# A pair's softmax normaliser kept in PSUM, its outputs scaled by VectorE, and a value product issued one step later

## Chip, core and metric

The kernel runs on one core of a Trainium2 chip. The metric is device time in microseconds, from the execution's start to its end. "TensorE" is the matmul engine, "VectorE" and "ScalarE" the two elementwise engines that can read PSUM (the matmul results' memory), "GpSimd" the fourth engine, which works on SBUF (the main on-chip memory) here, and "SP" the queue that issues most DMAs. In rows they are PE (with PEld for its weight loads), DVE, ACT, POOL and SP.

## What is computed

A transformer block for 8 batches: gated cross-attention of 512 latents on 1024 context rows with 16 heads of 64, then a routed mixture of 64 experts plus a shared one. The change touches the attention alone:

```
k  = apply_rope(ctx @ Wk);  q = lat @ Wq;  v = ctx @ Wv
attn = einsum('bhnd,bhsd->bhns', q, k) * DHEAD ** -0.5
attn = softmax(clip(attn, -11.0, 11.0), axis=-1)
out  = einsum('bhns,bhsd->bhnd', attn, v)
x    = x + tanh(g_xattn[0]) * (out @ Wo + bo)
x    = x + tanh(g_ffn[0]) * ffn(layernorm(x))      # routed experts
```

## The kernel before

`attention` handles the 16 heads as 8 pairs per batch. A pair has 8 steps, `c` = 0 to 7, one for each tile of 128 context rows. `p` is the pair's number in its batch (0 to 7), `g` its number overall, `m` is `p % 4`. The work of three neighbouring pairs overlaps: in iteration `g` the kernel projects keys, queries and values for pair `g`, attends for pair `g-1`, and finishes pair `g-2` ("tail"). Batches 0 and 1 are written out, batches 2 to 7 are one hardware loop.

Each engine runs a list written by hand, in order, and engines meet through semaphores: `x.wait_ge(s, n)` holds everything behind it on engine `x`.

In a step TensorE first makes the scores of the step's tile for both heads (L904). ScalarE takes the exponential into `e` (L1048, four buffers), GpSimd clips it (L1140), VectorE adds it to `e_sum` (L1288). Two steps later TensorE multiplies it with the values into `ps_o` (L969), which gathers eight tiles, so a pair's value products run from step 2 to step 1 of the next iteration: tile 0 at step 2, tile 1 at step 3. Between scores and value product TensorE does what the step holds: a projection of queries (L955, step 2), of keys (L945, steps 0 and 4), of values (L930, some steps of pairs with `m` 0 and 1), or transposes of the next batch's rows (L882, pair 7 and step 0 of pair 0).

When the last tile is in, at step 1, TensorE adds up `e_sum` over its partitions with a matmul by ones, into `ps_y` (L977, the denominators; `y_flat` is `ps_y` as 128x512). At step 2 the reciprocal is made: ScalarE's Ln of it (L1043) and the exponential of minus that (L1051) give a first value `r_den`; VectorE refines it by one step, (d r - 2) r, in two instructions: d r into `o_n` (L1291), then the rest into `r_den` (L1293). That is minus the reciprocal, and `minus_gate` puts the sign right later. Meanwhile ScalarE copies the unscaled outputs from `ps_o` to `o_raw` (L1041), which frees `ps_o` for tile 0 of the next pair. GpSimd multiplies `o_raw` by `r_den` into `o_n` in two halves, at steps 3 and 4 (L1136, L1142). TensorE projects `o_n` by `Wo` at steps 5 and 7 (L1005), again into `ps_y`, and VectorE adds that to the residual `x1` (L1211).

GpSimd and VectorE also carry the routing of the batch before: GpSimd issues indirect DMAs (L1120) in pairs 1 to 7; VectorE computes ranks and slots. In pairs 2 and 3 TensorE turns the router's normalised rows (`rows_now`, L312 and L320) at step 4.

Of the kernel before, what the change touches and what calls it, by code (L numbers as in the profile page):

```python
# [11 lines left out]
P = 128  # L12
# [694 lines left out]
def attention(nc, pers, rope, ins, wqk_dram, wv_dram, xs_dram, slots_dram, gates_dram, router):  # L707


    with ExitStack() as ctx:  # L710
# [20 lines left out]
        o_raw = sb("o_raw", [P, N])  # L731
# [32 lines left out]
        s_oraw, s_on, s_out, s_add = sem("s_oraw"), sem("s_on"), sem("s_out"), sem("s_add")  # L764

        SUM_READ = [1, 2, 3, 4, 5, 5, 6, 7]
        OUT = {5: 0, 7: 1}
        FINISH = (1, 2, 4, 6, 7)
# [109 lines left out]
        def _(pe):  # L878
# [11 lines left out]
            def step(g, m, c, project, attend, b=None, p=None):  # L890
# [16 lines left out]

                chunk = chunk_at(b, p, c) if project else None
# [51 lines left out]
                if attend if c >= 2 else tail:  # L960
                    tile = (c + 6) % 8
                    buf = (m + 3 if c >= 2 else m + 2) % 4
                    pe.wait_ge(s_clip, 1 + g * 8 + c)
                    if c == 2:
                        pe.wait_ge(s_oraw, g + 1)
                    if m == 2 and c == 1:
                        pe.wait_ge(s_v, 1 + (g // 4 + 1) * 8)
                    for hh in range(2):
                        mm = pe.matmul(ps_o[hh * DH:(hh + 1) * DH, :], v[:, tile, buf, hh * DH:(hh + 1) * DH],  # L969
                                       e[:, tile % 4, hh * N:(hh + 1) * N], start=(tile == 0), stop=(tile == 7))  # L970
                    mm.then_inc(s_pv, 1)
# [23 lines left out]

                if c in OUT and tail:
                    half = OUT[c]
                    pe.wait_ge(s_on, 2 + g * 2 + half + 1)
                    if half == 0:
                        pe.wait_ge(wo_loaded[jj], (g - jj) // 2 * 16 + 16)  # L1000
                    else:
                        pe.wait_ge(s_add, 2 + g * 2 + 1)
                    for i in range(2):
                        t = 2 * half + i
                        mm = pe.matmul(ps_y[:, i, :], o_n[:, t * P:(t + 1) * P], wo[:, jj], start=True, stop=True)  # L1005
                    mm.then_inc(s_out, 1)
# [4 lines left out]
        def _(act):  # L1011
# [16 lines left out]
            def step(g, m, c, project, attend, b=None, p=None):  # L1028
# [9 lines left out]
                if c == 2 and tail:  # L1038
                    act.wait_ge(s_pv, 2 + g * 8 + 2)
                    act.wait_ge(s_on, 2 + g * 2)  # L1040
                    act.activation(o_raw[:], ps_o[:], ACT.Copy).then_inc(s_oraw, 1)  # L1041
                    act.wait_ge(s_den, 1 + g + 1)
                    act.activation(r_den[:], y_flat, ACT.Ln).then_inc(s_log, 1)  # L1043
# [41 lines left out]
        def _(pool):  # L1085
# [10 lines left out]
            for skipped in (s_log, s_seed, s_part, s_rec, s_oraw, s_klo):  # L1096
                pool.sem_inc(skipped, 2)
            for skipped in (s_on, s_out, s_add):
                pool.sem_inc(skipped, 6)
# [23 lines left out]
            def step(g, m, c, project, attend, b=None, p=None):  # L1123
# [9 lines left out]
                if c == 3 and tail:  # L1133
                    pool.wait_ge(s_rec, g + 1)
                    pool.wait_ge(s_oraw, g + 1)
                    pool.tensor_tensor(o_n[:, 0:D], o_raw[:, 0:D], r_den[:, 0:D], ALU.mult).then_inc(s_on, 1)  # L1136
# [4 lines left out]
                if c == 4 and tail:  # L1141
                    pool.tensor_tensor(o_n[:, D:2 * D], o_raw[:, D:2 * D], r_den[:, D:2 * D], ALU.mult).then_inc(s_on, 1)  # L1142
# [15 lines left out]
        def _(dve):  # L1158
# [101 lines left out]
            def step(g, m, c, project, attend, b=None, p=None):  # L1260
# [28 lines left out]
                if c == 2 and tail:  # L1289
                    dve.wait_ge(s_seed, g + 1)  # L1290
                    dve.tensor_tensor(o_n[:], y_flat, r_den[:], ALU.mult).then_inc(s_part, 1)  # L1291
                    dve.wait_ge(s_part, g + 1)
                    dve.scalar_tensor_tensor(out=r_den[:], in0=o_n[:], scalar=2.0, in1=r_den[:],  # L1293
                                             op0=ALU.subtract, op1=ALU.mult).then_inc(s_rec, 1)
                if project and c == 2:
# [641 lines left out]
```

## Time and profile before

| what | value |
|---|---|
| median of 3 runs | 2501.02 us (2499.35 to 2506.37) |
| span of the profiled execution, first to last instruction | 2497.7 us |
| TensorE, matmuls | 2279.6 us busy, 91% |
| VectorE | 2022.6 us, 81% |
| GpSimd | 1733.2 us, 69% |
| ScalarE | 1541.5 us, 62% |
| attention with its pairs | some 75 to 1890 us of the span |

The profiled execution's own time is its span; the time of a run has in addition what lies around the first and last instruction. A busy engine need not be the bound in every stage: which wait ends last is read from the rows of a stage. Busy TensorE time is modelled from starts of pipelined matmuls, so two neighbouring rows can overlap by some hundredths of a microsecond.

### The profile page before, as it was taken

The page shows a single profiled execution, that of the slowest core. Times are in us where ns is not written, and L with a number is a line of the kernel's source. Part 1 is how long each engine was busy: PE and PEld are TensorE (multiplying, and loading weights), DVE is VectorE, ACT ScalarE, POOL GpSimd, SP SyncE. Part 2 cuts the span into 40 slices and gives each one's busy share as a digit, 9 for nine tenths or more (in the row PEclk, how much of TensorE's full clock was granted, in tenths as well). Part 3 has the DMA queues.
Part 4 walks back from the last instruction along what each step waited for, and adds up shares of the span by engine and source line. Part 5 has one row for each costly group of instructions (what it writes and reads, how often), then busy time and mean ns, then how long its engine had stood idle before and what let it go on. Part 6 is the DMA issues. An engine that isn't in the chain of part 4 may idle for free. (4 is left out here: it accounts for less than half of the span.)

```text
span 2497.7 us, 40655 instructions
## 1 busy us (share of the span) xinstructions
PE 2279.6 (91%) x11366; PEld 1272.1 (51%) x11366; DVE 2022.6 (81%) x3507; ACT 1541.5 (62%) x2620; POOL 1733.2 (69%) x1515
## 2 busy tenths in 40 slices
PE   3999999999999999999999999999997989999990
PEld 2444445444444444454444444444443668987770
DVE  4778787988988898888889888988896757788883
ACT  4667666756676666667666766665662337766660
POOL 2777685588868886877798688868874700277776
PEclk9999999999999999999999999999998999999995
DMA  9533443111211111111111121111114447799994
GB/s 343 192 127 123 144 154 123 39 62 47 73 48 60 43 60 62 64 60 52 58 47 60 46 74 47 60 48 62 51 52 158 160 150 259 262 327 316 331 321 131
DMA packets 163057, 305.76 MB, mean 122 GB/s; under 512 B 19763, under 2 KB 99059, under 8 KB 160115
## 3 DMA queue, kind: packets, MB, share of 16 engines
q1 hardware_dynamic: 134706, 235.40, 27.6%
q0 software_dynamic: 24576, 67.14, 8.2%
q8 instruction: 105, 1.72, 0.3%
q14 instruction: 150, 1.22, 0.2%
q10 hardware_dynamic: 3520, 0.27, 0.1%
HBM read 172.99 MB, written 129.76 MB: 121 GB/s over the span
## 5 line engine op out<-in xcount | busy, mean ns | idle before, releaser
L1140 POOL TENSOR_SCALAR e<-e 128x1024 f32<-128x1024 f32 x512 | 707.7, 1382 | 319.2 <-ACT e L1048 265.9
L1048 ACT ACTIVATE e<-scores 128x1024 f32<-128x1024 f32 x512 | 525.0, 1025 | 425.9 <-PE scores L904 382.2
L1288 DVE TENSOR_TENSOR e_sum<-e_sum,e 128x1024 f32<-128x1024 f32 x384 | 590.6, 1538 | 100.6 <-POOL e L1140 100.3
L969 PE MATMUL ps_o<-e,v 128*64 128x512 f32 x2048 | 558.8, 624 | 7.9 <-POOL e L1140 7.9
L904 PE MATMUL scores<-q_t,k_t 64*128 64x512 f32 x3072 | 503.7, 433 | 15.5 <-issue 9.7
L904 PEld LDWEIGHTS scores<-q_t,k_t 64*128 64x128 f32 x3072 | 253.2, 188 | 376.4 <-issue 288.2
L1883 POOL DMA_INDIRECT more<-results_in_blocks,index x256 | 246.7, 964 | 247.3 <-DMA results_in_blocks<-more 165.5
L1066 ACT ACTIVATE k_sw<-ps_k 32x512 f32<-32x512 f32 x512 | 301.7, 589 | 53.9 <-PE ps_k L945 48.5
L1120 POOL DMA_INDIRECT rows_in_blocks<-room,r_index_now x192 | 257.4, 1340 | 48.9 <-issue 47.9
L1132 POOL TENSOR_TENSOR k_c<-k_c,k_sw 128x512 f32<-128x512 f32 x128 | 192.6, 1505 | 46.7 <-DVE k_sw L1273 43.9
L945 PE MATMUL ps_k<-ctx_t,wqk 128*128 128x512 f32 x768 | 215.2, 416 | 1.0 <-DVE ctx_t L1164 0.3
L930 PE MATMUL ps_v<-wv,ctx_t 128*128 128x512 f32 x768 | 212.7, 412 | 2.4 <-ACT v L1059 2.4
L969 PEld LDWEIGHTS ps_o<-e,v 128*64 128x64 f32 x2048 | 102.1, 135 | 190.5 <-issue 157.5
L1800 PE MATMUL ps_out<-down_all,room 128*128 (+1 forms) x640 | 194.0, 385 | 2.3 <-DVE room L1858 1.4
L930 PEld LDWEIGHTS ps_v<-wv,ctx_t 128*128 128x128 f32 x768 | 134.8, 188 | 72.2 <-issue 45.5
L945 PEld LDWEIGHTS ps_k<-ctx_t,wqk 128*128 128x128 f32 x768 | 137.3, 192 | 65.9 <-issue 39.2
L1825 DVE SCALAR_TENSOR_TENSOR x<-more,gate,x 128x256 f32<-128x256 f32 x256 | 123.1, 481 | 50.7 <-DMA more<-results_in_blocks,index 49.5
L1780 PE MATMUL ps_hid<-x_nat,room 128*128 128x128 f32 x1024 | 157.4, 276 | 1.3 <-DVE room L1854 1.2
L1005 PE MATMUL ps_y<-wo,o_n 128*128 128x256 f32 x512 | 148.3, 413 | 11.2 <-DVE x L1211 7.6
L1278 DVE TENSOR_TENSOR k_t<-k_c,k_t 128x512 fp32r<-128x512 f32 x128 | 122.6, 958 | 42.8 <-ACT k_t L1074 42.7
L1005 PEld LDWEIGHTS ps_y<-wo,o_n 128*128 128x128 f32 x512 | 89.3, 195 | 127.7 <-issue 110.3
L1757 ACT ACTIVATE x_nat<-ps_x 128x256 f32<-128x256 f32 x320 | 121.2, 379 | 49.3 <-PE ps_x L1807 45.3
(286 smaller groups left out, 3498.6 us busy)
## 6 DMA issues: line engine op xcount, KB each, us to landing
rows_in_blocks<-room SPq DMA_DIRECT2D x16, 2560.0 KB, 10.7
x_nat<-rows_in_blocks SPq DMA_DIRECT2D x160, 256.0 KB, 5.1
results_in_blocks<-more SPq DMA_DIRECT2D x80, 512.0 KB, 4.1
wqk<-wqk_pairs SPq DMA_DIRECT2D x65, 512.0 KB, 3.5
wv<-wv_quads SPq DMA_DIRECT2D x17, 1024.0 KB, 4.8
x_nat<-in_ctx SPq DMA_DIRECT2D x9, 1024.0 KB, 7.8
wo<-in_L_xattn_Wo SPq DMA_DIRECT2D x66, 128.0 KB, 3.3
down_all<-in_L_ffn_down_w SPq DMA_DIRECT2D x16, 512.0 KB, 6.1
```

The costliest lines, as they stand in the source:

```text
L904: mm = pe.matmul(scores[:, c % 2, hh * N:(hh + 1) * N], k_t[rows, att, kp, c * P:(c + 1) * P], q_t[rows, att, qp, :], start=(part == 0), s ...
L930: mm = pe.matmul(ps_v[:], ctx_t[:, a, cc, tile * P:(tile + 1) * P], wv[:, bb, cc], start=(k == 0), stop=(k == 5))
L945: mm = pe.matmul(ps_k[:], wqk[:, jj, bb, cc, 1], ctx_t[:, a, cc, half * N:(half + 1) * N], start=(k == 0), stop=(k == 5))
L969: mm = pe.matmul(ps_o[hh * DH:(hh + 1) * DH, :], v[:, tile, buf, hh * DH:(hh + 1) * DH], e[:, tile % 4, hh * N:(hh + 1) * N], start=(tile ...
L1005: mm = pe.matmul(ps_y[:, i, :], o_n[:, t * P:(t + 1) * P], wo[:, jj], start=True, stop=True)
L1048: act.activation(e[:, c % 4], scores[:, c % 2], ACT.Exp, scale=SCALE).then_inc(s_exp, 1)
L1066: st = act.activation(k_sw[to], ps_k[of], ACT.Copy)
L1120: pool.indirect_dma_start(xs_dram, bass.IndirectOffsetOnAxis(ap=router.index_now[:, t, k:k + 1], axis=0), router.rows[:, t], None).then_in ...
L1140: pool.tensor_scalar(e[:, c % 4], e[:, c % 4], EXP_HI, EXP_LO, ALU.min, ALU.max).then_inc(s_clip, 1)
L1288: dve.tensor_tensor(total, e[:, 0] if c == 2 else total, e[:, tile % 4], ALU.add).then_inc(s_sum, 1)
L1800: pe.matmul(ps_y[:, i % 4, 0:D], act_g[:, i % 4], w, start=True, stop=True).then_inc(s_dn, 1)
L1883: pool.indirect_dma_start(land[:, k], None, y_dram[0:blocks_of(b, k) * P, :], bass.IndirectOffsetOnAxis(ap=at, axis=0)).then_inc(y_in[k], 16)
```

## The change

VectorE's first multiply writes its product back to `ps_y` and no longer to `o_n`, so `o_n` is free. ScalarE's copy to `o_raw` and GpSimd's two multiplies are gone. VectorE multiplies `ps_o` by `r_den` into `o_n` itself, in one 128x512 instruction. As `ps_o` is read later, the first value product of a pair (tile 0) is issued at step 3, after that step's scores and just ahead of tile 1's, and waits for VectorE's multiply.

```
         SUM_READ = [1, 2, 3, 4, 5, 5, 6, 7]
         OUT = {5: 0, 7: 1}
+        VALUES = {2: (), 3: (2, 3)}
...
+                def values():
+                    for late in (() if not (attend if c >= 2 else tail) else VALUES.get(c, (c,))):
+                        tile = (late + 6) % 8
+                        buf = (m + 3 if c >= 2 else m + 2) % 4
+                        pe.wait_ge(s_clip, 1 + g * 8 + late)
+                        if late == 2:
+                            pe.wait_ge(s_on, g + 1)
...
+                if c == 3:
+                    values()
...
-                    if c == 2:
-                        pe.wait_ge(s_oraw, g + 1)
...
+                if c != 3:
+                    values()
...
-                    pe.wait_ge(s_on, 2 + g * 2 + half + 1)
+                    pe.wait_ge(s_on, g + 1)
...
                 if c == 2 and tail:
-                    act.wait_ge(s_pv, 2 + g * 8 + 2)
-                    act.wait_ge(s_on, 2 + g * 2)
-                    act.activation(o_raw[:], ps_o[:], ACT.Copy).then_inc(s_oraw, 1)
+                    act.wait_ge(s_on, g)
                     act.wait_ge(s_den, 1 + g + 1)
...
-                if c == 3 and tail:
-                    pool.wait_ge(s_rec, g + 1)
-                    pool.wait_ge(s_oraw, g + 1)
-                    pool.tensor_tensor(o_n[:, 0:D], o_raw[:, 0:D], r_den[:, 0:D], ALU.mult).then_inc(s_on, 1)
...
-                if c == 4 and tail:
-                    pool.tensor_tensor(o_n[:, D:2 * D], o_raw[:, D:2 * D], r_den[:, D:2 * D], ALU.mult).then_inc(s_on, 1)
...
-                    dve.tensor_tensor(o_n[:], y_flat, r_den[:], ALU.mult).then_inc(s_part, 1)
+                    dve.tensor_tensor(y_flat, y_flat, r_den[:], ALU.mult).then_inc(s_part, 1)
                     dve.wait_ge(s_part, g + 1)
-                    dve.scalar_tensor_tensor(out=r_den[:], in0=o_n[:], scalar=2.0, in1=r_den[:],
+                    dve.scalar_tensor_tensor(out=r_den[:], in0=y_flat, scalar=2.0, in1=r_den[:],
                                              op0=ALU.subtract, op1=ALU.mult).then_inc(s_rec, 1)
+                    dve.wait_ge(s_rec, g + 1)
+                    dve.wait_ge(s_pv, 2 + g * 8 + 2)
+                    dve.wait_ge(s_out, 2 + g * 2)
+                    dve.tensor_tensor(o_n[:], ps_o[:], r_den[:], ALU.mult).then_inc(s_on, 1)
```

TensorE's list before, in a pair 0, from the denominators at step 1 (ps_y<-e_sum) to the scores of step 4; each row is an instruction, with its count and the semaphores it waits for:

```order
L977 MATMUL ps_y<-e_sum,ones_dh 64x512 [waits s_sum,s_add]
L977 MATMUL ps_y<-e_sum,ones_dh 64x512
L904 MATMUL scores<-q_t,k_t 128x512 [waits s_exp]
L904 MATMUL scores<-q_t,k_t 128x512 x5
L955 MATMUL ps_k<-lat_t,wqk 128x512 [waits s_cos]
L955 MATMUL ps_k<-lat_t,wqk 128x512 x5
L969 MATMUL ps_o<-e,v 64x512 [waits s_oraw,s_clip]
L969 MATMUL ps_o<-e,v 64x512
L904 MATMUL scores<-q_t,k_t 128x512 [waits s_exp]
L904 MATMUL scores<-q_t,k_t 128x512 x5
L930 MATMUL ps_v<-wv,ctx_t 128x512 [waits s_v,s_affine,wv_loaded]
L930 MATMUL ps_v<-wv,ctx_t 128x512 x5
```

The same place of TensorE's list with the change (L918 is the value product, L946 the value projection, L971 the query projection, L983 the denominators):

```order
L983 MATMUL ps_y<-e_sum,ones_dh 64x512 [waits s_sum,s_add]
L983 MATMUL ps_y<-e_sum,ones_dh 64x512
L904 MATMUL scores<-q_t,k_t 128x512 [waits s_exp]
L904 MATMUL scores<-q_t,k_t 128x512 x5
L971 MATMUL ps_k<-lat_t,wqk 128x512 [waits s_cos]
L971 MATMUL ps_k<-lat_t,wqk 128x512 x5
L904 MATMUL scores<-q_t,k_t 128x512 [waits s_exp]
L904 MATMUL scores<-q_t,k_t 128x512 x5
L918 MATMUL ps_o<-e,v 64x512 [waits s_on,s_clip]
L918 MATMUL ps_o<-e,v 64x512
L918 MATMUL ps_o<-e,v 64x512 [waits s_clip]
L946 MATMUL ps_v<-wv,ctx_t 128x512 [waits s_v,s_affine,wv_loaded]
```

The scores of step 3 have moved ahead of tile 0's value product; the two value products stand together, ahead of the value projection, and the first waits for `s_on` in place of `s_oraw`.

VectorE's list at step 2 of a pair with the change, from the rotation of the keys in step 1 on:

```order
L1270 TENSOR_TENSOR k_c<-ps_k,cos_t 128x512 [waits s_klo,s_swapped]
L1271 TENSOR_TENSOR k_sw<-k_sw,sin_t 128x512
L1286 TENSOR_TENSOR e_sum<-e 128x1024 [waits s_den,s_clip]
L1289 TENSOR_TENSOR ps_y<-ps_y,r_den 128x512 [waits s_seed]
L1291 SCALAR_TENSOR_TENSOR r_den<-ps_y,r_den 128x512 [waits s_part]
L1296 TENSOR_TENSOR o_n<-ps_o,r_den 128x512 [waits s_out,s_pv,s_rec]
L1299 TENSOR_TENSOR q_t<-ps_k,q_t 128x512 [waits s_qe]
```

The multiply of `ps_o` is new there, between the refined reciprocal and the low part of the queries (`q_t`); the other rows stood in this order before.

## Rows read from the trace of the kernel before

**Rows 1.** Windows view, attention stage: busy us (x instructions), granted clock, DMA.
```profile
core 0 of [0], span 2497.7 us
75.00:1890.00 1815.00, 1745.33 (x8180) 840.33 (x8178) 1547.33 (x2147) 1190.83 (x1666) 1395.29 (x1143) 0.98 0.21 71
```

**Rows 2.** Lines view of TensorE, 75 to 1890 us: busy, mean ns, idle before.
```profile
L969 PE MATMUL ps_o<-e,v 128*64 128x512 f32 x2042 | 557.3, 624 | 7.9 <-POOL e L1140 7.9
...
L977 PE MATMUL ps_y<-e_sum,ones_dh 128*64 128x512 f32 x252 | 66.7, 608 | 16.5 <-DVE e_sum L1288 16.5
...
L320 PE MATMUL ps_y<-ident,rows_now 128*128 128x128 f32 x56 | 12.3, 359 | 22.2 <-DVE rows_now L312 22.2
```

**Rows 3.** Timeline of one pair 1: start us, duration us, engine, instruction, idle before.
```profile
975.49 1.03 PE L977 MATMUL ps_y<-e_sum,ones_dh 128*64 128x512 f32 x4
...
976.45 0.96 PE L904 MATMUL scores<-q_t,k_t 64*128 64x512 f32 x6
976.57 0.60 ACT L1043 ACTIVATE r_den<-ps_y 128x512 f32<-128x512 f32 x1 [0.18 <-PE ps_y L977]
...
977.34 1.65 PE L955 MATMUL ps_k<-lat_t,wqk 128*128 128x512 f32 x6
977.53 1.03 ACT L1048 ACTIVATE e<-scores 128x1024 f32<-128x1024 f32 x1 [0.36 <-PE scores L904]
...
978.45 0.62 ACT L1051 ACTIVATE r_den<-r_den 128x512 f32<-128x512 f32 x1
...
978.92 1.08 PE L969 MATMUL ps_o<-e,v 128*64 128x512 f32 x4
...
979.11 0.69 DVE L1291 TENSOR_TENSOR o_n<-ps_y,r_den 128x512 f32<-128x512 f32 x1 [1.31 <-ACT r_den L1051]
...
979.83 0.69 DVE L1293 SCALAR_TENSOR_TENSOR r_den<-o_n,r_den 128x512 f32<-128x512 f32 x1
979.93 0.96 PE L904 MATMUL scores<-q_t,k_t 64*128 64x512 f32 x6
```

**Rows 4.** Tile view of `o_raw`: duration ns minimum/median/maximum.
```profile
L1136 POOL TENSOR_TENSOR o_n<-o_raw,r_den x64: 714/740/1782, 104.9 to 1896.4; 128x256 f32<-128x256 f32 x64
L1142 POOL TENSOR_TENSOR o_n<-o_raw,r_den x64: 720/1582/1722, 110.3 to 1897.1; 128x256 f32<-128x256 f32 x64
```

**Rows 5.** Tile view of `ps_y`: VectorE's residual addition.
```profile
L1211 DVE SCALAR_TENSOR_TENSOR x<-ps_y,minus_gate,x x128: 733/742/753, 112.4 to 1902.3; 128x512 f32 x96, 128x512 f32<-128x512 f32 x32
```

**Rows 6.** Timeline: denominators and first multiply of a pair 4, 7 and 0.
```profile
826.26 1.08 PE L977 MATMUL ps_y<-e_sum,ones_dh 128*64 128x512 f32 x4 [1.22 <-DVE e_sum L1288]
...
830.66 0.68 DVE L1291 TENSOR_TENSOR o_n<-ps_y,r_den 128x512 f32<-128x512 f32 x1
...
913.02 1.08 PE L977 MATMUL ps_y<-e_sum,ones_dh 128*64 128x512 f32 x4 [0.68 <-DVE e_sum L1288]
...
917.89 0.68 DVE L1291 TENSOR_TENSOR o_n<-ps_y,r_den 128x512 f32<-128x512 f32 x1
...
944.54 1.03 PE L977 MATMUL ps_y<-e_sum,ones_dh 128*64 128x512 f32 x4
...
949.37 0.68 DVE L1291 TENSOR_TENSOR o_n<-ps_y,r_den 128x512 f32<-128x512 f32 x1
```

**Rows 7.** Timeline of TensorE: what follows idle times of different length.
```profile
1249.74 1.11 PE L320 MATMUL ps_y<-ident,rows_now 128*128 128x128 f32 x4 [3.12 <-DVE rows_now L312]
1250.78 1.65 PE L904 MATMUL scores<-q_t,k_t 64*128 64x512 f32 x6
1252.36 1.97 PE L969 MATMUL ps_o<-e,v 128*64 128x512 f32 x4
...
1401.58 1.65 PE L904 MATMUL scores<-q_t,k_t 64*128 64x512 f32 x6 [2.84 <-DVE k_t L1278]
...
1892.52 1.08 PE L977 MATMUL ps_y<-e_sum,ones_dh 128*64 128x512 f32 x4 [1.79 <-DVE e_sum L1288]
```

**Rows 8.** Windows view behind the idle time of 3.12 us; the granted clock is third from the end.
```profile
1250.80:1254.30 3.50, 3.50 (x12) 1.14 (x11) 3.50 (x4) 1.62 (x2) 3.26 (x3) 0.50 0.00 0
```

More of the change, by code:

```diff
@@ L730, in attention @@
         ones = sb("ones_dh", [P, DH])
-        o_raw = sb("o_raw", [P, N])
         r_den = sb("r_den", [P, N])
@@ L763, in attention @@
         s_den, s_log, s_seed, s_part, s_rec = sem("s_den"), sem("s_log"), sem("s_seed"), sem("s_part"), sem("s_rec")
-        s_oraw, s_on, s_out, s_add = sem("s_oraw"), sem("s_on"), sem("s_out"), sem("s_add")
+        s_on, s_out, s_add = sem("s_on"), sem("s_out"), sem("s_add")
         SUM_READ = [1, 2, 3, 4, 5, 5, 6, 7]
         OUT = {5: 0, 7: 1}
+        VALUES = {2: (), 3: (2, 3)}
         FINISH = (1, 2, 4, 6, 7)
@@ L906, in step @@
                     mm.then_inc(s_scores, 1)
+                def values():
[5 more added lines that the diff above has]
+                            pe.wait_ge(s_on, g + 1)
+                        if m == 2 and c == 1:
+                            pe.wait_ge(s_v, 1 + (g // 4 + 1) * 8)
+                        for hh in range(2):
+                            mm = pe.matmul(ps_o[hh * DH:(hh + 1) * DH, :], v[:, tile, buf, hh * DH:(hh + 1) * DH],
+                                           e[:, tile % 4, hh * N:(hh + 1) * N], start=(tile == 0), stop=(tile == 7))
+                        mm.then_inc(s_pv, 1)
+                if c == 3:
+                    values()
                 chunk = chunk_at(b, p, c) if project else None
@@ L958, in step @@
                     mm.then_inc(s_q, 1)
[L960 to L963, printed above, removed]
-                    if c == 2:
-                        pe.wait_ge(s_oraw, g + 1)
[L966 to L971, printed above, removed]
+                if c != 3:
+                    values()
                 if c == 1 and tail:
@@ L1095, in _ @@
             pool.sem_inc(s_den, 3)
-            for skipped in (s_log, s_seed, s_part, s_rec, s_oraw, s_klo):
+            for skipped in (s_log, s_seed, s_part, s_rec, s_on, s_klo):
                 pool.sem_inc(skipped, 2)
-            for skipped in (s_on, s_out, s_add):
+            for skipped in (s_out, s_add):
                 pool.sem_inc(skipped, 6)
```

## The prediction, made before the changed kernel was run

> **What bounds the kernel now.** I began with the windows view of the attention stage. TensorE is busy for 1745.33 of its 1815.00 us [rows 1], so all its waiting in that stage is 69.7 us, and nothing done to another engine can give back more than that. The lines view of TensorE then says what it waits for [rows 2]: 22.2 us for the router's rows (`rows_now`), 16.5 us for the denominators' sum (`e_sum`), 7.9 us for clipped exponentials from GpSimd. The rest of the 69.7 us are waits for the residual addition and for the first scores after the loop's branch. GpSimd, whose work the change cuts, therefore ends few of TensorE's waits. The timeline of one ordinary pair (p = 1) [rows 3] shows how tightly TensorE is packed around the place that changes: denominators at 975.49, scores of step 2 at 976.45, query projection at 977.34, value product of tile 0 at 978.92, scores of step 3 at 979.93, each starting where the one before ends. A wait put into this row lengthens the kernel, unless a later wait of TensorE shrinks by it.
>
> **What is removed.** ScalarE loses one copy per pair of a 128x512 tile, the size of its Ln at 976.57 (0.60 us [rows 3]). ScalarE is not what TensorE waits for here: its next exponential starts at 977.53, set by the scores that end at 977.41. So that is worth nothing, and hides behind TensorE's scores. GpSimd loses two multiplies per pair, with medians 740 and 1582 ns, 64 times each [rows 4]: about 64 x 2.3 = 149 us of a side engine. Its value is bounded from below by nothing and from above by the waits it ends or feeds, 16.5 + 7.9 = 24.4 us [rows 2].
>
> **What is added.** VectorE gets one 128x512 multiply per pair that reads `ps_o`; the nearest row is the multiply of `ps_y` by `r_den` in the same pair, 0.69 us [rows 3]. VectorE's first multiply now writes PSUM, and its second instruction reads PSUM where it read SBUF. No row of before shows VectorE writing PSUM. From below it is the 0.69 us of today; from above I allow 0.79 us more, since GpSimd's multiply, the slowest uncontended one of two tensors, takes 740 ns for half the columns [rows 4], so 1.48 us for all. The row it is nearest to is VectorE's own: I take 0.69. The second instruction I take as 0.74 us, from VectorE's scalar_tensor_tensor that reads `ps_y` for the residual (median 742 ns [rows 5]), against 0.69 today [rows 3]. The Trainium skill, "VectorE: DVE Perf Modes", section "The TRN2 errata", gives an instruction that reads PSUM 62 cycles, about 65 ns, more of fixed time than one that reads SBUF. As an estimate from its figures, two such instructions would put some 64 x 0.13 = 8 us on the sum; the trace does not agree for a multiply, where the one that reads `ps_y` takes the 0.69 us of the one beside it that reads only SBUF.
>
> **What is moved, and the new wait.** The value product of tile 0 overwrites `ps_o`. Before, it waited for ScalarE's copy. Now it waits for the last of a chain: denominators, Ln, the exponential of step 2, second exponential, three VectorE instructions. To give the chain time it is issued behind the scores of step 3. What is queued behind it on TensorE is everything: the value product of tile 1, then the value projection or the row transposes of that step, then step 4. On VectorE the subtraction for `q_t` now queues behind the new multiply; TensorE wants its result only at the key projection of step 4, two value products of 1.01 us and a group of scores after the wait ends, which covers its 0.7 us. No DMA changes its place; those on SP that wait for projections or outputs follow TensorE.
>
> Worked out in the ordinary pair [rows 3]. TensorE is ready earlier than before: without the value product at 978.92 the scores of step 3 start there, and take 0.89 us to the next start, as 976.45 to 977.34 shows. Ready: 979.81. The chain: the first multiply starts at 979.11 as now, because it waits for ScalarE's second exponential (978.45 + 0.62), which waits for the exponential of step 2 (977.53), which waits for TensorE's scores; none of these is touched. The second instruction starts at 979.83 and takes 0.74. The third waits on three semaphores; the exponential at 977.53 has three too and starts 0.12 us after the scores end at 977.41, against 0.03 to 0.04 for one. So it starts at 980.69, ends at 981.38, and TensorE starts 0.05 us later at 981.43. **TensorE stands for 981.43 - 979.81 = 1.62 us.** Put as a rule: the first multiply starts 3.62 us after the denominators' matmul, and the stall is that delay less 2.00 us.
>
> Now the eight pairs of a batch. Pairs 3, 5 and 6 repeat the rows of pair 1 to within 0.03 us: 1.62 each for four pairs. In pair 0 VectorE and ScalarE are behind with routing work: 949.37 - 944.54 = 4.83, so 2.83. In pair 7 it is 917.89 - 913.02 = 4.87, so 2.87. In pair 4 it is 830.66 - 826.26 = 4.40, so 2.40 [rows 6]. In pair 2 the stall comes ahead of the wait of 3.12 us for `rows_now` at 1249.74 [rows 7], which hangs on a chain of GpSimd and VectorE that nothing here delays: what TensorE loses earlier it no longer waits there, net 0.
>
> Given back: the denominators of pair 4 wait 1.22 us for `e_sum` and those of pair 7 wait 0.68 us [rows 6]. The engines behind get the stalls as time to catch up, and GpSimd has 2.3 us less per pair, so I count both as gone: pair 4 nets 1.18, pair 7 nets 2.19. A batch costs 4 x 1.62 + 2.83 + 0 + 1.18 + 2.19 = 12.7 us. Seven batches are like that: 88.8 us. Batch 0 has six such pairs and no routing: 6 x 1.62 = 9.7 us. The last pairs behind the loop have TensorE waiting anyway: 0.
>
> The clock. After an idle time of 3.12 us TensorE runs at a granted clock of 0.50, that is 1.2 of 2.4 GHz [rows 8]: the next scores take 1.65 instead of 0.96 us, the next value product 1.97 instead of some 1.08 us, 1.6 us in all [rows 7]. After 2.84 us its scores take 1.65 as well; after 1.79 us a group of denominators takes 1.08 us, near its 1.03 at 975.49 [rows 3, 7]. The common stall of 1.62 us lies on the harmless side. The stalls of pairs 0 and 7 lie right at the shortest one that lost the clock; I count one loss for the two: 7 x 1.6 = 11.2 us.
>
> Sum: 88.8 + 9.7 + 11.2 = 109.7 us. The profiled execution spans 2497.7 us [rows 1] and the median of the runs is 2501.0, so 3.3 us lie around the span; the change does not touch them. 2501.0 + 109.7 = **2610 us**, a span of some 2607.
>
> **Rivals.** (1) *Every stall loses the clock.* The Trainium skill, "TensorE: Matmul & The Clock Gate", section "HAM oscillation", describes kernels whose gaps between bursts of matmuls put the clock back to half again and again. The trace speaks against it at this length: 1.79 us lost nothing [rows 7]. But that is one gap among slack work, not one in every pair. If true, the other 48 stalls (4 x 7, the 7 of pair 4, the other of pairs 0 and 7 in seven batches, 6 of batch 0) cost 1.6 us more: 2610 + 77 = 2687.
>
> (2) *The others catch up and give most of it back.* With a stall in each pair VectorE and GpSimd are on time everywhere: pairs 0, 4 and 7 fall to 1.62, no clock is lost, and the 24.4 us of waits for `e_sum` and clips go. Seven batches of 7 x 1.62 = 79.4, plus 9.7, less 24.4: 65 us, 2566. For it speaks that pair 4 and pair 7 start from GpSimd's and VectorE's backlog; against it that the delay in pair 0 is routing work, which stays.
>
> (3) *Faster.* GpSimd's relief is what counts and the chain runs ahead of TensorE. It decides from the point where the stall is below 69.7 / 64 = 1.09 us per pair, so the chain from 979.11 would have to be 0.5 us shorter than three VectorE instructions in a row. Only if it were hidden wholly, and the 24.4 us came back, would the time be 2477. Against it: three instructions of 0.69 us that wait for one another cannot be shorter than 2.07 us, which puts `ps_o` free at 981.18 at the earliest: a stall of 1.4 us, above that point.
>
> **How the numbers follow.** The forecast has 0.66, rival 1 0.12, rival 2 0.17, rival 3 and no change 0.05. Measurement tells about 0.3%, 7.5 us, from no change. The range goes from 2565 (rival 2) to 2670: the upper end holds the forecast with VectorE's write to PSUM at its upper bound (64 x 0.79 = 50 us) and both clock losses of pairs 0 and 7 (11 us). Rival 3 and most of rival 1 are left out. Faster 0.03, same 0.02, slower 0.95.
>
> **What would show it.** In the profile after: the first value product of each pair has a new idle time on TensorE, released by VectorE's `o_n`, of about 1.6 us in pairs 1, 3, 5, 6 and near 2.8 in 0 and 7; VectorE's three instructions in a row take about 0.7 us each; `rows_now` is waited for less; the waits for `e_sum` are shorter; GpSimd is busy some 150 us less. If that idle time is absent or below 1.1 us, the chain is shorter than I think; if the granted clock falls after it in ordinary pairs, rival 1 holds.

## The result, and the profile after

The changed kernel takes 2617.71 us (median of four runs, 2614.9 to 2621.34). The kernel before took 2503.08 us in the four runs timed beside it (2499.35 to 2506.37). The ratio is 1.0466, with an interval from 1.0451 to 1.0481: slower by 114.6 us. The profiled execution took 2616.74 us, with a span of 2614.8 us.

The page's busy times of the kernel after, in us, with shares of the span and counts of instructions:

```profile
PE 2295.6 (88%) x11366; PEld 1287.7 (49%) x11366; DVE 2022.5 (77%) x3571; ACT 1507.1 (58%) x2556; POOL 1542.5 (59%) x1387
```

TensorE's share has fallen and GpSimd is busy 190.7 us less. Windows view of the attention stage of the kernel after, up to its last output projection (columns: window and length; busy us of PE, PEld, DVE, ACT, POOL, each with its instructions; granted clock, DMA share, GB/s):

```profile
75.00:2021.56 1946.56, 1765.38 (x8194) 858.26 (x8192) 1555.28 (x2228) 1158.68 (x1605) 1207.59 (x1018) 0.97 0.20 67
```

The kernel before over the same work, up to its own last output projection:

```profile
75.00:1902.25 1827.25, 1751.25 (x8194) 842.91 (x8190) 1554.28 (x2163) 1192.65 (x1669) 1396.69 (x1145) 0.98 0.21 71
```

The stage grew by 1946.56 - 1827.25 = 119.3 us, the whole span by 2614.8 - 2497.7 = 117.1. TensorE's idle time in it went from 1827.25 - 1751.25 = 76.0 to 181.2 us, which is 105.2 us; its busy time grew by 14.1 us for the same 8194 matmuls, in a stage whose granted clock fell from 0.98 to 0.97. Lines view of TensorE after, 75 to 2010 us (the place that answers to the end of the window in [rows 2]), in the columns of [rows 2]:

```profile
L918 PE MATMUL ps_o<-e,v 128*64 128x512 f32 x2042 | 564.2, 642 | 145.5 <-DVE o_n L1296 136.4 <-POOL e L1140 9.1
...
L983 PE MATMUL ps_y<-e_sum,ones_dh 128*64 128x512 f32 x252 | 65.9, 600 | 7.7 <-DVE e_sum L1286 7.4
L320 PE MATMUL ps_y<-ident,rows_now 128*128 128x128 f32 x56 | 9.2, 286 | 8.3 <-DVE rows_now L312 8.3
```

Against [rows 2] the reader is to see one new wait and three smaller ones. Value products wait 136.4 us for VectorE's `o_n`. In return the router's rows are waited for 8.3 us (22.2 before), the denominators 7.7 (16.5 before), and the output projections' waits for the residual, 6.7 us before, are gone: 29.4 us given back. The waits at the scores gave back 1.1 us more (14.4 after, 15.5 before).

The three VectorE instructions of the chain after, each with minimum, median and maximum in ns over 64 instructions:

```profile
L1289 DVE TENSOR_TENSOR ps_y<-ps_y,r_den x64: 684/699/700, 99.9 to 2014.5; 128x512 f32<-128x512 f32 x64
...
L1291 DVE SCALAR_TENSOR_TENSOR r_den<-ps_y,r_den x64: 691/692/692, 100.7 to 2015.3; 128x512 f32<-128x512 f32 x64
...
L1296 DVE TENSOR_TENSOR o_n<-ps_o,r_den x64: 691/691/692, 101.4 to 2016.0; 128x512 f32<-128x512 f32 x64
```

Timeline of a pair 1 after, the place that answers to [rows 3] (start, duration, engine, instruction, idle time before it and what ended that):

```profile
1529.90 1.03 PE L983 MATMUL ps_y<-e_sum,ones_dh 128*64 128x512 f32 x4
...
1531.75 1.65 PE L971 MATMUL ps_k<-lat_t,wqk 128*128 128x512 f32 x6
...
1533.34 0.96 PE L904 MATMUL scores<-q_t,k_t 64*128 64x512 f32 x6
1533.52 0.70 DVE L1289 TENSOR_TENSOR ps_y<-ps_y,r_den 128x512 f32<-128x512 f32 x1 [1.31 <-ACT r_den L1055]
1534.25 0.69 DVE L1291 SCALAR_TENSOR_TENSOR r_den<-ps_y,r_den 128x512 f32<-128x512 f32 x1
1534.98 0.69 DVE L1296 TENSOR_TENSOR o_n<-ps_o,r_den 128x512 f32<-128x512 f32 x1
1535.82 1.94 PE L918 MATMUL ps_o<-e,v 128*64 128x512 f32 x8 [1.52 <-DVE o_n L1296]
```

TensorE is through with the scores of step 3 at 1533.34 + 0.96 = 1534.30 and stands until 1535.82, while VectorE still has most of the second and the whole third instruction to do. The idle time is 1.52 us; in the loop pairs 3, 5 and 6 repeat it to within 0.03. The other pairs of the loop have more: pair 4 2.24, pair 2 2.65 to 2.68, pair 0 between 2.0 and 4.0 (mean of six 3.1), and pair 7 5.85 in all six batches of the loop (3.9 in batch 1). Most pairs of batches 0 and 1 have 1.43. The loop's six batches take 103.7 us more than before, 17.3 each, out of the stage's 119.3; batches 0 and 1 take 17.4 us more, and the last pairs, behind the loop, 1.9 us less.

Pair 7 is where the forecast failed. A pair 7 of the kernel after, from its denominators to the value product:

```profile
1457.58 1.08 PE L983 MATMUL ps_y<-e_sum,ones_dh 128*64 128x512 f32 x4
...
1460.22 4.31 DVE L471 SCALAR_TENSOR_TENSOR r_opened<-r_over,r_opened 128x64 f32<-128x64 f32 x3
...
1460.93 1.29 POOL L1136 TENSOR_TENSOR k_c<-k_c,k_sw 128x512 f32<-128x512 f32 x1
...
1465.59 0.69 DVE L1289 TENSOR_TENSOR ps_y<-ps_y,r_den 128x512 f32<-128x512 f32 x1
...
1467.87 3.40 PE L918 MATMUL ps_o<-e,v 128*64 128x512 f32 x8 [5.84 <-DVE o_n L1296]
```

The same instructions in a pair 7 of the kernel before:

```profile
1377.54 1.08 PE L977 MATMUL ps_y<-e_sum,ones_dh 128*64 128x512 f32 x4 [0.68 <-DVE e_sum L1288]
...
1379.84 1.46 DVE L471 SCALAR_TENSOR_TENSOR r_opened<-r_over,r_opened 128x64 f32<-128x64 f32 x3
1379.88 1.08 POOL L1140 TENSOR_SCALAR e<-e 128x1024 f32<-128x1024 f32 x1
...
1382.27 1.36 POOL L1132 TENSOR_TENSOR k_c<-k_c,k_sw 128x512 f32<-128x512 f32 x1
1382.42 0.68 DVE L1291 TENSOR_TENSOR o_n<-ps_y,r_den 128x512 f32<-128x512 f32 x1
```

Before, the first multiply starts 4.88 us after the denominators; after, 8.01 us. The three instructions of L471 stand ahead of it on VectorE: they count the router's blocks, have 64 columns each, and took 1.46 us together; now they take 4.31. Shorter stretches of the timeline after show them one by one, beside GpSimd:

```profile
1460.22 2.08 DVE L471 SCALAR_TENSOR_TENSOR r_opened<-r_over,r_opened 128x64 f32<-128x64 f32 x1
...
1462.30 1.04 POOL L1140 TENSOR_SCALAR e<-e 128x1024 f32<-128x1024 f32 x1
...
1462.34 2.19 DVE L471 SCALAR_TENSOR_TENSOR r_opened<-r_over,r_opened 128x64 f32<-128x64 f32 x2
```

The first ends at 1462.30, just behind GpSimd's key addition (1462.22), and the other two end at 1464.53, just behind the second of GpSimd's two clips (1464.46). Each ends with the GpSimd instruction beside it. Before, one of the three was held, by a clip (0.94 of the 1.46 us); GpSimd's key addition came 4.73 us after the denominators and now comes 3.35 us after them, with two clips right behind.

What the idle times do to the clock, as windows of the kernel after: behind an idle time of 5.84 us (pair 7), of 1.52 (pair 1) and of 2.65 (pair 2), then in another batch's pair 2, from its wait for `rows_now` on. The columns are those of the windows view above; the granted clock is third from the end:

```profile
1467.90:1471.30 3.40, 3.40 (x9) 0.89 (x10) 2.19 (x5) 0.00 (x0) 0.00 (x0) 0.56 0.00 0
1535.80:1539.20 3.40, 3.38 (x14) 1.60 (x14) 2.27 (x2) 0.00 (x0) 2.43 (x3) 1.00 0.00 0
1566.15:1569.60 3.45, 3.45 (x10) 0.89 (x10) 1.20 (x2) 0.63 (x1) 3.16 (x5) 0.54 0.02 5
578.40:583.40 5.00, 4.95 (x18) 2.35 (x18) 4.06 (x5) 1.62 (x2) 3.49 (x2) 0.66 0.07 26
```

Behind 1.52 us the granted clock is 1.00, that is 2.4 GHz, and eight value products take 1.94 us (the timeline of pair 1); behind 5.84 and 2.65 us it is mostly the lower level, 1.2 GHz, and eight take 3.40 to 3.44. Not every idle time of 2 to 2.7 us lost it: in a pair 0 of the same profile 2.01 us did not. Nor did the stall of 2.65 us in three of the loop's six pairs 2, but there the clock fell after the next idle time, the 1.82 us ahead of `rows_now`.

```profile
578.45 0.66 PE L320 MATMUL ps_y<-ident,rows_now 128*128 128x128 f32 x4 [1.82 <-DVE rows_now L312]
...
1503.45 1.94 PE L918 MATMUL ps_o<-e,v 128*64 128x512 f32 x8 [2.01 <-DVE o_n L1296]
...
1566.15 3.44 PE L918 MATMUL ps_o<-e,v 128*64 128x512 f32 x8 [2.65 <-DVE o_n L1296]
...
1573.42 0.66 PE L320 MATMUL ps_y<-ident,rows_now 128*128 128x128 f32 x4 [0.20 <-DVE rows_now L312]
```

The first and the last row answer to the first of [rows 7]. Behind the stall of pair 2 the wait of 3.12 us for `rows_now` is down to 0.2 or 0.3 in the three batches that lost the clock at the stall, and to 1.82 in the three that did not.

### The profile page after: what moved, and what is told of

It reads as the page before. It is cut to its first block and busy times, and to the rows that moved or that the text cites. A ratio compares the mean times of both kernels' runs of the same rounds, so it can differ in the third digit from the quotient of the medians.

```text
span 2614.8 us, 40382 instructions
## 1 busy us (share of the span) xinstructions
PE 2295.6 (88%) x11366; PEld 1287.7 (49%) x11366; DVE 2022.5 (77%) x3571; ACT 1507.1 (58%) x2556; POOL 1542.5 (59%) x1387
## 5 line engine op out<-in xcount | busy, mean ns | idle before, releaser
L1140 POOL TENSOR_SCALAR e<-e 128x1024 f32<-128x1024 f32 x512 | 676.3, 1321 | 661.7 <-ACT e L1052 614.9
L918 PE MATMUL ps_o<-e,v 128*64 128x512 f32 x2048 | 565.5, 642 | 145.5 <-DVE o_n L1296 136.4
L1286 DVE TENSOR_TENSOR e_sum<-e_sum,e 128x1024 f32<-128x1024 f32 x384 | 580.2, 1511 | 59.3 <-POOL e L1140 58.9
L904 PE MATMUL scores<-q_t,k_t 64*128 64x512 f32 x3072 | 499.0, 430 | 14.4 <-DVE k_t L1276 11.3
L918 PEld LDWEIGHTS ps_o<-e,v 128*64 128x64 f32 x2048 | 116.8, 139 | 349.1 <-issue 315.4
L1124 POOL DMA_INDIRECT rows_in_blocks<-room,r_index_now x192 | 248.9, 1297 | 54.1 <-issue 54.1
L946 PE MATMUL ps_v<-wv,ctx_t 128*128 128x512 f32 x768 | 217.5, 419 | 2.4 <-ACT v L1063 2.4
L946 PEld LDWEIGHTS ps_v<-wv,ctx_t 128*128 128x128 f32 x768 | 138.5, 193 | 91.3 <-issue 63.7
L1063 ACT ACTIVATE v<-ps_v 128x512 f32<-128x512 f32 x128 | 76.4, 597 | 176.9 <-PE ps_v L946 174.7
L1276 DVE TENSOR_TENSOR k_t<-k_c,k_t 128x512 fp32r<-128x512 f32 x128 | 95.2, 744 | 102.2 <-ACT k_t L1078 102.2
L1270 DVE TENSOR_TENSOR k_c<-ps_k,cos_t 128x512 f32<-128x512 f32 x128 | 88.1, 689 | 101.1 <-ACT k_sw L1070 101.0
```

Source lines behind the costliest of these rows:

```text
L904: mm = pe.matmul(scores[:, c % 2, hh * N:(hh + 1) * N], k_t[rows, att, kp, c * P:(c + 1) * P], q_t[rows, att, qp, :], start=(part == 0), s ...
L946: mm = pe.matmul(ps_v[:], ctx_t[:, a, cc, tile * P:(tile + 1) * P], wv[:, bb, cc], start=(k == 0), stop=(k == 5))
L1124: pool.indirect_dma_start(xs_dram, bass.IndirectOffsetOnAxis(ap=router.index_now[:, t, k:k + 1], axis=0), router.rows[:, t], None).then_in ...
L1140: pool.tensor_scalar(e[:, c % 4], e[:, c % 4], EXP_HI, EXP_LO, ALU.min, ALU.max).then_inc(s_clip, 1)
L1286: dve.tensor_tensor(total, e[:, 0] if c == 2 else total, e[:, tile % 4], ALU.add).then_inc(s_sum, 1)
```

## The experiments

The theory was that the whole cost is one dependency: TensorE's first value product waits for three VectorE instructions in a row, at a place where TensorE has nothing else to do. The rivals were that one of the other parts costs time by itself (normaliser in PSUM, VectorE's extra multiply, the later value product), or that every stall costs clock as well. A ratio is always to the kernel before, run on the same chip.

**One part alone: the value product a step later.** The kernel before, with tile 0's value product at step 3 and still waiting for ScalarE's copy.

```
+        VALUES = {2: (), 3: (2, 3)}
...
+                        if late == 2:
+                            pe.wait_ge(s_oraw, g + 1)
...
+                if c == 3:
+                    values()
```

> The kernel before, with the value product of tile 0 issued at step 3 behind that step's scores, but still waiting only for ScalarE's copy of the outputs. Chain theory (TensorE stands because the product waits for denominators, Ln, exponential and three VectorE instructions): the copy is long done by then, so no idle time in front of that product and 2503 us within 8. Rival, order theory (the new place of the product costs by itself, by what it is put beside or by holding up ScalarE's fourth exponential buffer): a good part of the 115 us, 2540 or more.

Measured: 2497.91 us (2496.54 to 2502.2), ratio 0.9979 (0.9969 to 0.9988). Its lines view of TensorE, the value products:

```profile
L919 PE MATMUL ps_o<-e,v 128*64 128x512 f32 x2048 | 546.0, 623 | 9.1 <-POOL e L1147 9.0
```

None of them waits for anything but the clips. The move costs nothing by itself; it brings at most 0.2%.

**One part alone: the normaliser in PSUM.**

```
-                    dve.tensor_tensor(o_n[:], y_flat, r_den[:], ALU.mult).then_inc(s_part, 1)
+                    dve.tensor_tensor(y_flat, y_flat, r_den[:], ALU.mult).then_inc(s_part, 1)
...
-                    dve.scalar_tensor_tensor(out=r_den[:], in0=o_n[:], scalar=2.0, in1=r_den[:],
+                    dve.scalar_tensor_tensor(out=r_den[:], in0=y_flat, scalar=2.0, in1=r_den[:],
```

> The kernel before, with VectorE's first multiply writing its product to the denominators' place in PSUM and the second instruction reading it there; copy, GpSimd products and order as before. Chain theory: writing PSUM costs some 0.01 us in a median of 0.70 us, nothing waits for it on TensorE: 2503 us within 8. Rival, PSUM theory (a write to PSUM or two accesses to one bank slow VectorE): first multiply above 0.9 us, and slower by 10 us or more.

Measured: 2500.39 us (2496.96 to 2505.11), ratio 0.9985 (0.9976 to 0.9995). The multiply that writes PSUM, in its source view:

```profile
L1291 DVE TENSOR_TENSOR ps_y<-ps_y,r_den x64: 687/699/700, 99.7 to 1894.8; 128x512 f32<-128x512 f32 x64
```

The median is 699 ns. Writing PSUM is no cost worth a term, and the time is as good as the same. Two things have moved all the same. TensorE's wait for `e_sum` at the denominators is 11.6 us where the kernel before has 18.3 over its whole span, and pair 7 has lost its old schedule:

```profile
1376.77 1.03 PE L977 MATMUL ps_y<-e_sum,ones_dh 128*64 128x512 f32 x4
...
1379.36 3.44 DVE L471 SCALAR_TENSOR_TENSOR r_opened<-r_over,r_opened 128x64 f32<-128x64 f32 x3
1380.07 1.27 POOL L1132 TENSOR_TENSOR k_c<-k_c,k_sw 128x512 f32<-128x512 f32 x1
...
1383.88 0.69 DVE L1291 TENSOR_TENSOR ps_y<-ps_y,r_den 128x512 f32<-128x512 f32 x1
```

GpSimd's key addition comes 3.30 us after the denominators instead of 4.73, beside the counting instructions, and the first multiply 7.11 us after them instead of 4.88. It is so in all six batches of the loop, and GpSimd still has both its multiplies here.

**Everything but the dependency: the copy kept.** The changed kernel with ScalarE's copy to `o_raw` put back. The value product stands at step 2 again and waits for the copy; VectorE multiplies `o_raw`, so its work and GpSimd's relief are those of the change.

```
-        VALUES = {2: (), 3: (2, 3)}
+        VALUES = {}
...
-                            pe.wait_ge(s_on, g + 1)
+                            pe.wait_ge(s_oraw, g + 1)
...
+                    act.activation(o_raw[:], ps_o[:], ACT.Copy).then_inc(s_oraw, 1)
...
-                    dve.tensor_tensor(o_n[:], ps_o[:], r_den[:], ALU.mult).then_inc(s_on, 1)
+                    dve.tensor_tensor(o_n[:], o_raw[:], r_den[:], ALU.mult).then_inc(s_on, 1)
```

> The changed kernel with ScalarE's copy of the outputs kept and the value product of tile 0 back at step 2, waiting only for that copy; VectorE scales the copy in one multiply, GpSimd has no products. VectorE and GpSimd have the load of the changed kernel, TensorE does not wait for the chain. Chain theory: no idle time in front of the value product, and the 16.5 and 7.9 us of waits for the denominators' sum and for clips are in part given back: 2480 to 2505 us. Rival, load theory (VectorE's added multiply of 0.69 us in 64 pairs, or GpSimd's earlier clips that collide with VectorE, make it slower): 2530 us or more.

Measured: 2486.3 us (2483.75 to 2488.26), ratio 0.9929 (0.9911 to 0.9947), 0.7% less than the kernel before. Its lines view of TensorE:

```profile
L919 PE MATMUL ps_o<-e,v 128*64 128x512 f32 x2046 | 560.0, 626 | 6.4 <-POOL e L1140 6.4
...
L981 PE MATMUL ps_y<-e_sum,ones_dh 128*64 128x512 f32 x256 | 67.6, 606 | 8.3 <-DVE e_sum L1286 8.3
L320 PE MATMUL ps_y<-ident,rows_now 128*128 128x128 f32 x56 | 11.9, 350 | 25.1 <-DVE rows_now L312 25.1
```

The wait for `o_n` at the value products is gone. Normaliser in PSUM and outputs scaled by VectorE are together a gain of 17 us; what costs 2617.7 - 2486.3 = 131 us is that TensorE waits for them, with pair 7's longer delay in it. The denominators' wait for `e_sum` is 8.3 us here, against 18.3 over the whole span before, without any stall; 11.6 of it were left with the normaliser in PSUM alone, so GpSimd's relief can have brought only the smaller part. The wait for `rows_now` stays at 25.1, so its fall in the changed kernel was TensorE being later.

GpSimd's multiplies are gone here as in the changed kernel, and yet pair 7 has the schedule of the kernel before:

```profile
1366.32 1.08 PE L981 MATMUL ps_y<-e_sum,ones_dh 128*64 128x512 f32 x4
...
1368.61 1.46 DVE L471 SCALAR_TENSOR_TENSOR r_opened<-r_over,r_opened 128x64 f32<-128x64 f32 x3
...
1371.04 1.37 POOL L1136 TENSOR_TENSOR k_c<-k_c,k_sw 128x512 f32<-128x512 f32 x1
1371.19 0.69 DVE L1289 TENSOR_TENSOR ps_y<-ps_y,r_den 128x512 f32<-128x512 f32 x1
```

The key addition starts 4.72 us after the denominators, and the three counting instructions take 1.46 us.

**The dependency shortened: the outputs scaled first.** The changed kernel with VectorE's output multiply ahead of the two refining instructions. It leaves the refinement of the reciprocal, and with it the sign, out of the outputs, so it shows times alone.

```
+                    pe.wait_ge(s_rec, g + 1)
...
+                    dve.tensor_tensor(o_n[:], ps_o[:], r_den[:], ALU.mult).then_inc(s_on, 1)
                     dve.tensor_tensor(y_flat, y_flat, r_den[:], ALU.mult).then_inc(s_part, 1)
+                    dve.wait_ge(s_on, g + 1)
...
-                    dve.tensor_tensor(o_n[:], ps_o[:], r_den[:], ALU.mult).then_inc(s_on, 1)
```

> The changed kernel with VectorE's multiply of the outputs put ahead of the two refining instructions, which follow it: the outputs are scaled by the unrefined reciprocal, with the other sign, so this part of the computation is changed. VectorE's load is the same, the chain in front of the value product is two instructions shorter. Chain theory: 1.45 us less in front of each value product, so ordinary pairs keep an idle time below 0.2 us, pair 7 some 4.4, pair 0 some 1.6; 57 pairs by 1.45 us are 83 us: 2525 to 2545 us. Load theory: no change from 2617 us.

Measured: 2539.47 us (2536.66 to 2541.64), ratio 1.0135 (1.0117 to 1.0153). Its lines view of TensorE:

```profile
L918 PE MATMUL ps_o<-e,v 128*64 128x512 f32 x2048 | 566.9, 644 | 56.2 <-DVE o_n L1292 54.5 <-POOL e L1141 0.2
```

Two instructions less in the chain take 1.46 us off the stalls of pairs 2, 4 and 7. Ordinary pairs then have none; pair 7 keeps 4.38 us and pair 0 some 2.1, and these two are most of the 54.5 us (6 x 4.38 and 2.6 in batch 1 for pair 7 alone). Pair 2 keeps 1.2 us, pair 4 0.8.

**The stall covered: the value products behind the projection.** The changed kernel with the value products of step 3 issued behind that step's value projection or transposes.

```
-                if c == 3:
-                    values()
...
-                if c != 3:
-                    values()
+                values()
...
+                    if tile == 0:
+                        act.wait_ge(s_pv, 1 + g * 8 + 4)
```

> The changed kernel with the two value products of step 3 behind what else that step holds: the value projection (1.59 us, pairs 0, 1, 4, 5) or the transposes (0.59 us, pair 7); ScalarE's copy of the first projected value tile waits for the value product that reads the old one. Chain theory: the projection runs while the chain ends, so the idle time falls by 1.5 to 1.6 us in pairs 0, 1, 4, 5 and by 0.6 us in pair 7; 7 x 6.8 us and some 4 us of batch 0 are 52 us: 2560 to 2575 us. Order or load theory: no change from 2617 us.

Measured: 2544.85 us (2544.72 to 2548.18), ratio 1.0165 (1.0131 to 1.0198). Lines and windows view:

```profile
L918 PE MATMUL ps_o<-e,v 128*64 128x512 f32 x2048 | 555.0, 631 | 99.1 <-DVE o_n L1295 99.1
```

```profile
75.00:1948.32 1873.32, 1746.55 (x8192) 850.28 (x8191) 1562.84 (x2228) 1163.02 (x1605) 1198.11 (x1018) 0.98 0.20 69
```

Pairs 1 and 5, whose step 3 has a value projection of 1.6 us, no longer stand; pair 4 stands for 0.65, pair 0 for 1.9 to 2.5, pair 7 for 5.25. Idle time in the stage fell from 181.2 to 126.8 us, by 54.4 us, as expected (52), but the time fell by 73 and missed the expected 2560 to 2575 us: TensorE is also busy 18.8 us less than in the changed kernel, at a granted clock of 0.98 instead of 0.97. I had not put that into the expectation.

**Pair 7: the routing moved.** The changed kernel with the routing instructions of pair 7's step 1 (L461 to L471) behind the chain instead of ahead of it.

```
-                if (p, c) == (7, 1):
+                if (p, c) == (7, 2):
                     router.overflow(dve)
                     router.count_blocks(dve)
-                if (p, c) == (7, 2):
```

> The changed kernel with VectorE's counting of expert blocks in pair 7 moved from step 1, ahead of the chain, to step 2, behind it. If that work ahead of the chain makes pair 7's idle time of 5.85 us, it falls to the ordinary 1.5 us and the clock is kept there: 7 x (4.3 + some 1.5) = 41 us, 2575 to 2590 us. If pair 7 is bound by ScalarE's and VectorE's row work up to the loop's branch whatever happens at step 3, the loss comes back there and the time stays above 2605 us.

Measured: 2572.51 us (2569.7 to 2577.09), ratio 1.0273 (1.0238 to 1.0309): 45 us, or some 6.5 for each of seven pairs 7, off the changed kernel, and 2.5 us below the expected range. The timeline of a pair 7:

```profile
1436.31 1.94 PE L918 MATMUL ps_o<-e,v 128*64 128x512 f32 x8 [1.52 <-DVE o_n L1295]
```

Pair 7 now stalls like an ordinary pair and keeps the clock: 5.84 - 1.52 = 4.3 us of idle time, and 3.40 - 1.94 = 1.5 us in the matmuls behind it.

**Pair 7: GpSimd held back.** The routing stays ahead of the chain; GpSimd's key addition in pair 7 waits until VectorE has scaled the outputs.

```
+                if c == 2 and p == 7 and tail:
+                    pool.wait_ge(s_on, g + 1)
```

> The changed kernel with GpSimd held in pair 7 at step 2, ahead of its key addition and clips, until VectorE has scaled the outputs. Collision theory: VectorE's three counting instructions took 4.31 us in the changed kernel and 1.46 us before because GpSimd's addition and clips ran beside them without a break; held back, they take below 1.6 us, and pair 7's idle time falls from 5.85 to some 2.9 us: about 7 x 3 = 20 us less, 2590 to 2605 us, if GpSimd's later clips are not waited for. Backlog theory (VectorE simply has more to do there): the three stay near 4.3 us and the time at 2617 us or above.

Measured: 2595.99 us (2594.9 to 2596.34), ratio 1.0363 (1.033 to 1.0397). Timeline of a pair 7:

```profile
1447.43 0.74 DVE L471 SCALAR_TENSOR_TENSOR r_opened<-r_over,r_opened 128x64 f32<-128x64 f32 x3
...
1451.55 1.98 PE L918 MATMUL ps_o<-e,v 128*64 128x512 f32 x4 [2.30 <-DVE o_n L1298]
```

Over the whole run none of the counting instructions takes more than 226 ns. In the changed kernel, in the source view (minimum, median and maximum in ns over 21 instructions):

```profile
L471 DVE SCALAR_TENSOR_TENSOR r_opened<-r_over,r_opened x21: 224/1082/2086, 467.9 to 1962.1; 128x64 f32<-128x64 f32 x21
```

With nothing moved on VectorE, the three instructions take 0.74 us instead of 4.31 and the stall falls by 3.54 us. So the long delay in pair 7 is GpSimd's work running beside VectorE's, and not the routing as such. Four value products behind it still take 1.98 us, where eight take 1.94 at the full clock, so 2.30 us of idle time lost the clock here.

**Both placements.** Value products behind the projection, and the routing behind the chain.

> The changed kernel with both placements: value products behind the projection or the transposes, and pair 7's counting behind the chain. Chain theory: idle times of some 0.1 us in pairs 1 and 5, 0.7 in 4, 0.9 in 7, 1.5 left in pairs 3 and 6 that have no projection at step 3; the two gains add: 2525 to 2540 us, still slower than the kernel before.

Measured: 2506.59 us (2505.32 to 2514.74), ratio 1.0009 (0.9992 to 1.0026). Lines view:

```profile
L918 PE MATMUL ps_o<-e,v 128*64 128x512 f32 x2048 | 548.4, 624 | 67.5 <-DVE o_n L1294 67.5
```

The two gains add but for 7 us: 2617.7 - 72.9 - 45.2 = 2499.6. The expectation, written before either gain was measured, had them add too, but the two were larger than expected, and its 2525 to 2540 us were missed by 18. What stays are 67.5 us of waits: in the loop 2.66 in pair 2, 1.5 in pairs 3 and 6, 0.6 to 2.5 in pair 0 (mean of six 1.75), 0.92 in pair 7 and 0.65 in pair 4.

**The best of it.** The version with the copy kept, with tile 0's value product at step 3 as in the change.

> ScalarE's copy kept, VectorE scales the copy, no products on GpSimd, as in the version that measured 2486 us, but with the value product of tile 0 at step 3, where it measured 5 us less than the kernel before when it alone was moved. Chain theory: TensorE waits for the copy alone, so the place is worth only what it takes from waits for clips and for the denominators' sum, some 15 us in all: 2478 to 2488 us. If the place had mattered through the wait, it would be above 2500 us.

Measured: 2484.46 us (2483.5 to 2485.23), ratio 0.993 (0.9917 to 0.9944). Its value products wait 6.8 us, all of it for clips. That is the same time as with the value product at step 2: the 0.2% that the move brought alone do not come on top.

## Why the prediction was right in sum, and where it missed

The forecast was 2610 us, and 2617.7 was measured: 109 against 114.6 us lost. The mechanism is shown: with the copy kept the loss is not there, with the chain shortened or covered it shrinks. That the sum came so close is in part luck, as terms that were too small and terms that were too large nearly made up for each other.

**The ordinary pair** was nearly as worked out: 1.52 us instead of 1.62. The first multiply starts 1533.52 - 1529.90 = 3.62 us after the denominators, the very delay of [rows 3]. The second instruction takes 0.69, not 0.74, and the third's three waits add 0.04 us over its predecessor's end, not 0.12. Against that TensorE starts 0.15 us after `o_n` ends where I had 0.05. It is also ready 0.08 us later.

**The step that failed is pair 7's delay**, "In pair 7 it is 917.89 - 913.02 = 4.87, so 2.87". It was 8.01 us and 5.85 us. I read the delay of the kernel before and took it to stay as it was; it was one of the routing beside GpSimd's schedule of that kernel. In the changed kernel GpSimd runs its key addition and clips earlier and without a break, and those now lie beside VectorE's counting instructions. Holding GpSimd back and moving the routing each take this away, which shows that the two have to meet.

What makes GpSimd early is not that its two multiplies are gone: taking them away is neither needed for it nor enough. With the normaliser in PSUM alone it still has them and its key addition comes 3.30 us after the denominators; with the copy kept they are gone and it comes after 4.72, as before. The runs divide by something else. The versions that keep the late key addition (the kernel before, the value product moved alone, both with the copy kept) have, in the chain of each pair, one VectorE instruction with two inputs from SBUF: `r_den` from `o_n` and `r_den`, or `o_n` from `o_raw` and `r_den`. The changed kernel, the normaliser in PSUM alone and the version that scales first have none, and their key addition comes 3.28 to 3.35 us after the denominators. That holds for all six batches of the loop, so the early key addition came with the first part of the change, which the prediction priced by VectorE's own time alone. The versions with the copy kept have that part too, but their multiply of `o_raw` is such an instruction again. By which steps one such instruction per pair holds GpSimd back until pair 7 is not shown. In the changed kernel, where the multiplies are gone as well, a second clip follows right behind the first, and the three counting instructions take 4.31 us instead of the 3.44 of the normaliser alone.

**Term by term**, from one pair's denominators to the next, as means of the loop's six batches. Pairs 6, 7 and 0, which the prediction put at 1.62 + 2.19 + 2.83 + 1.6 = 8.24 us with the clock, cost 12.7 us. Pairs 1 and 5 cost 2.9 instead of 3.24, and pairs 3 and 4 together 2.7 instead of 2.80: their stalls are a little shorter (1.52 and 2.24), and the waits for `e_sum` ahead of pairs 4 and 7 went from 1.2 and 0.68 us to less than 0.1, as forecast. Pair 2 was put at zero and is a gain of 0.7 or 1.4 us, 1.05 in the mean: its stall of 2.65 us takes the place of most or of a part of a wait of 3.12 us. A batch of the loop thus costs 17.3 us instead of 12.7 + 1.6 = 14.3. Against that batches 0 and 1 cost 17.4 us, not the 9.7 + 14.3 = 24 they had in the sum: the prediction took batch 1 for one like the loop's, but in the kernel before its first multiplies in pairs 0 and 4 start 3.59 us after the denominators, as in an ordinary pair.

**The clock** was put at 11.2 us for one loss in pairs 0 and 7, and TensorE's busy time grew by 14.1. The places are not those named alone: in the loop pair 7 loses it every time, pair 0 five times in six, pair 4 once, and every pair 2 once, at its stall or behind the next idle time. Rival 1 is refuted: some 1.5 us of idle time in four pairs of every batch left the granted clock at 1.00. Of rival 2 more than half of the wait for `e_sum` came back but nothing of that for clips (7.9 before, 9.1 after), and the delays of pairs 0, 4 and 7 did not fall to the ordinary one. Rival 3's bound held: with the copy kept everything else in the change is worth 17 us, below its 24.4; GpSimd's relief is a part of that, not separated from the normaliser's.

**PSUM.** The write was taken as 0.69 us and measured 0.699. The price in the Trainium skill's "VectorE: DVE Perf Modes", section "The TRN2 errata", by which two instructions would each take some 65 ns more for reading PSUM, is not what the trace shows: `r_den` from `ps_y` has a median of 692 ns here and had 693 when it read SBUF. GpSimd's busy time fell by 191 us where 149 were forecast: the two multiplies were 139 us (82.2 and 56.8 in the lines view of the kernel before), and the 510 clips take 674.2 us instead of 705.6.

## What to carry to other kernels

A buffer that TensorE refills should be freed by the earliest and shortest reader there is; a copy on an engine with time to spare is cheap if it keeps a chain of dependent instructions out of TensorE's list. Price a new wait for each variant of the loop's body, not for the ordinary one alone, and take the delay of the kernel before only where nothing in the change moves the engine next to it. Moving an operand from SBUF to PSUM can change when the engine beside works, even where it costs nothing by itself: look what that engine's instructions will lie beside then.

## What the runs showed of the hardware that was not expected

VectorE's counting instructions, which have two SBUF inputs, are held until GpSimd's instruction beside them ends: they take 225 ns alone and, in the loop of the changed kernel, 1072 to 2086 ns beside the key addition and clips, with ends that follow GpSimd's by 0.08 us. The Trainium skill, "SBUF — State Buffer", section "SBUF: two separate sides", has this as a rule: the two engines share a pair of ports, whichever starts first holds it for its whole instruction, and a VectorE instruction with two SBUF inputs wants it. The trace agrees in the ends above, and in an instruction that now reads one input from PSUM: `r_den` never takes more than 692 ns, where reading both from SBUF it took up to 1719 in the kernel before. The multiply into `o_n` shows the same: 691 to 692 ns from `ps_o`, up to 1754 from `o_raw` with the copy kept. The trace does not agree in one place: the first of the three counting instructions starts 0.71 us before the key addition, by the profile, and is still held to its end. The indirect DMA that GpSimd issues just ahead is not enough to explain that, as with GpSimd held back it lies beside the same instructions and they take 225 ns; the cause stays open. The source view of `r_den` in the kernel before, and of the multiply from `o_raw` with the copy kept:

```profile
L1293 DVE SCALAR_TENSOR_TENSOR r_den<-o_n,r_den x64: 691/693/1719, 100.1 to 1895.6; 128x512 f32<-128x512 f32 x64
...
L1296 DVE TENSOR_TENSOR o_n<-o_raw,r_den x64: 691/827/1754, 101.4 to 1883.8; 128x512 f32<-128x512 f32 x64
```

So the change's first part does take an instruction out of GpSimd's way, which may be where its 0.15% come from; that was not separated. Idle times of TensorE of 1.7 to 2.7 us lost the clock in some places and not in others (1.73 us did not in a pair 2 of the changed kernel, 1.74 us did in the version with both placements), which stays open; no stall of some 1.5 us did.
